# Two-layer graph network on one core: layer 1 of groups 0 to 3 in two pairs of tiles, layer 0 of groups 5 to 7 placed further forward and copied out by ScalarE

## The diff under test

Groups 0 to 3 (`PAIRED`) are worked in two halves: VectorE makes x1 of two tiles, their residual, statistics and norm, then the same for the other two, with the split of the first half between; TensorE transposes and multiplies the first half ahead of the second. Groups 4 to 7 keep all four tiles together on VectorE, with the transposes of the first pair two aggregation rows ahead of those of the second. Layer 0 of groups 5 to 7 (pairs of tiles 10 to 15) is issued before and just after the column transposes of group 0, in the banks `work`, `acc0`, `L4` and `L5`, and ScalarE copies it out behind chunks 14 and 15 of group 0 and chunks 0 to 3 of group 1. The places of ScalarE's layer 1 operations between the chunks are set anew, and two x1 buffers change places.

```diff
@@ -34,10 +35,16 @@
 TURNED = 2
-AHEAD = {1: 6, 2: 6, 3: 6}
-
-SPLIT_BEHIND = {0: (9, 12, 14), 1: (10, 13, 15), 2: (11, 14, 15), 3: (12, 15, 15), 4: (13, 15, 15), 5: (15, 15, 15),
-                6: (15, 15, 15)}
+PAIRED = 4
+
+AHEAD = {1: 5, 2: 6, 3: 6}
+
+
+SPLIT_BEHIND = {0: ((1, 4), (1, 7), (1, 9), (1, 12)), 1: ((2, 5), (2, 8), (2, 9), (2, 13)),
+                2: ((3, 7), (3, 11), (3, 12), (3, 15)), 3: ((4, 9), (4, 12), (4, 14), (4, 15)),
+                4: ((5, 13), (5, 15), (5, 13), (5, 15)), 5: ((6, 15),) * 4, 6: ((7, 15),) * 4}
+
+TAKE_BEHIND = {(0, 14): 10, (0, 15): 11, (1, 0): 12, (1, 1): 13, (1, 2): 14, (1, 3): 15}
 FINAL_ORDER = [GROUPS - 1, 0] + list(range(GROUPS - 2, 0, -1))
 RSQRT_SEED = float(0x5F1FFFF9)
@@ -86,7 +93,7 @@
         x_in = [quarter(5, 3)] + [quarter(6, e) for e in range(4)] + [quarter(0, 1), quarter(4, 1), quarter(5, 1)]
-        x1 = [spare[:, :], quarter(7, 2), quarter(0, 0), x0T[:, :], quarter(3, 1)] + x_in[EARLY:]
+        x1 = [spare[:, :], quarter(7, 2), x0T[:, :], quarter(0, 0), quarter(3, 1)] + x_in[EARLY:]
         own = [quarter(7, 3)] + [selfs[:, :]] * (GROUPS - 1)
         x1_end = list(x1)
@@ -137,7 +144,7 @@
         work = [bank("work0"), bank("work1")]
         acc0 = [bank("acc0_0"), bank("acc0_1")]
         L4, L5, T, Sb = bank("L4"), bank("L5"), bank("T"), bank("S")
-        L0_BANK = {g: work if g == 6 else [L4, L5] for g in range(GROUPS)}
+        L0_BANK = {g: work if g == 5 else acc0 if g == 6 else [L4, L5] for g in range(GROUPS)}
         L1_BANK = [L4, T, L5, L4]
         TP_BANK = [T, L5]
         END_BANKS = {GROUPS - 1: work, 0: acc0, 6: [L4, L5], 5: [T, Sb], 4: work, 3: acc0, 2: [L4, L5]}
@@ -164,6 +171,10 @@
         def uses(n):
             return [m for m in range(n + 1) if slot_of(m) == slot_of(n)]
+
+        def part(g, h):
+
+            return 2 * g + h if g < PAIRED else PAIRED + g
         block = ctx.enter_context(nc.Block())
@@ -232,10 +243,15 @@
                 nc.scalar.activation(mask8[:, o:o + CT * IW], stage[slot_of(n)], ACT.Sign, saturate=False
                                      ).then_inc(S["mask_ready"], 1)
-            def x1_high(g):
-                for p in range(2):
-                    act.wait_ge(S["tp_ready"], 2 * g + p + 1)
-                    nc.scalar.copy(x1T_hi[p][:, :], TP_BANK[p][:, :]).then_inc(S["x1hi_ready"], 1)
+            def x1_high(g, p):
+                act.wait_ge(S["tp_ready"], 2 * g + p + 1)
+                nc.scalar.copy(x1T_hi[p][:, :], TP_BANK[p][:, :]).then_inc(S["x1hi_ready"], 1)
+
+            def take_l0(n):
+                g, half = n // 2, n % 2
+                act.wait_ge(S["l0_ready"], n + 1)
+                nc.scalar.copy(l0_32[:, g * GD + half * 2 * D:g * GD + (half + 1) * 2 * D], L0_BANK[g][half][:, :]
+                               ).then_inc(S["l0_late"], 1)
             def y_high(g, tiles):
                 for k in tiles:
@@ -261,15 +277,22 @@
                     if g == GROUPS - 1 and c == CHUNKS // 2:
                         act.wait_ge(S["own_moved"], 2)
                     convert(g, c)
-                    if g >= 1:
-                        split, first, last = SPLIT_BEHIND[g - 1]
-                        if c == split:
-                            x1_high(g - 1)
-                        if c == first:
-                            y_high(g - 1, (0, 1))
-                        if c == last:
-                            y_high(g - 1, (2, 3))
-            x1_high(GROUPS - 1)
+                    if (g, c) in TAKE_BEHIND:
+                        take_l0(TAKE_BEHIND[g, c])
+                    for late in range(max(0, g - 1), min(g, GROUPS - 2) + 1):
+                        pair0, first, pair1, last = SPLIT_BEHIND[late]
+                        if pair0 == (g, c):
+                            x1_high(late, 0)
+                        if late < PAIRED and first == (g, c):
+                            y_high(late, (0, 1))
+                        if pair1 == (g, c):
+                            x1_high(late, 1)
+                        if late >= PAIRED and first == (g, c):
+                            y_high(late, (0, 1))
+                        if last == (g, c):
+                            y_high(late, (2, 3))
+            x1_high(GROUPS - 1, 0)
+            x1_high(GROUPS - 1, 1)
             y_high(GROUPS - 1, range(TPG))
             for n, g in enumerate(FINAL_ORDER[:-1]):
                 act.wait_ge(S["shift_ready"], n + 1)
@@ -311,6 +334,9 @@
                 dve.wait_ge(S["l0_ready"], 2 * g + half + 1)
                 nc.vector.tensor_copy(l0_32[:, g * GD + half * 2 * D:g * GD + (half + 1) * 2 * D],
                                       L0_BANK[g][half][:, :]).then_inc(S["l0_taken"], 1)
+
+            def tiles_of(g, h):
+                return range(2 * h, 2 * h + 2) if g < PAIRED else range(TPG)
             def degrees(g):
                 dve.wait_ge(S["s_ready"], g + 1)
@@ -368,53 +394,58 @@
                 nc.vector.scalar_tensor_tensor(out=scale, in0=rt_, scalar=5 / 4, in1=scale,
                                                op0=ALU.add, op1=ALU.mult).then_inc(done, 1)
-            def chain(g):
-
-                degrees(g)
-                x = x_in[g]
+            def residual(g, h=0):
+
+                x, tiles = x_in[g], tiles_of(g, h)
                 dve.wait_ge(S["scol_ready"], g + 1)
-                dve.wait_ge(S["l0_taken"], 2 * g + 2)
-                for k in range(TPG):
+                if g < EARLY:
+                    dve.wait_ge(S["l0_taken"], 2 * g + 2)
+                else:
+                    dve.wait_ge(S["l0_late"], 2 * (g - EARLY) + 2)
+                for k in tiles:
                     pre = l0_32[:, g * GD + k * D:g * GD + (k + 1) * D]
                     nc.vector.scalar_tensor_tensor(out=pre, in0=wnsum[:, :], scalar=scol[:, k:k + 1], in1=pre,
                                                    op0=ALU.mult, op1=ALU.add).then_inc(S["pre_ready"], 1)
                 dve.wait_ge(x_got[g], 16)
-                for k in range(TPG):
+                for k in tiles:
                     dve.wait_ge(S["pre_ready"], g * TPG + k + 1)
                     nc.vector.scalar_tensor_tensor(out=x[:, k * D:(k + 1) * D],
                                                    in0=l0_32[:, g * GD + k * D:g * GD + (k + 1) * D], scalar=0.0,
                                                    in1=x[:, k * D:(k + 1) * D], op0=ALU.max, op1=ALU.add
                                                    ).then_inc(S["u_ready"], 1)
-                for k in range(TPG):
+
+            def normed(g, h=0):
+                x, n, tiles = x_in[g], part(g, h) + 1, tiles_of(g, h)
+                a, b = tiles[0], tiles[-1] + 1
+                for k in tiles:
                     dve.wait_ge(S["u_ready"], g * TPG + k + 1)
                     nc.vector.bn_stats(stats[:, k * BN:(k + 1) * BN], x[:, k * D:(k + 1) * D]).then_inc(S["st_ready"], 1)
-                for k in range(TPG):
+                for k in tiles:
                     dve.wait_ge(S["st_ready"], g * TPG + k + 1)
                     nc.vector.bn_aggr(mv[:, 2 * k:2 * k + 2], stats[:, k * BN:(k + 1) * BN]).then_inc(S["mv_ready"], 1)
-                dve.wait_ge(S["mv_ready"], (g + 1) * TPG)
-                inv_std(mv[:, :].rearrange("p (k c) -> p c k", c=2)[:, 1, :], rstd[:, :], TPG, SCALE, EPS,
+                dve.wait_ge(S["mv_ready"], g * TPG + b)
+                inv_std(mv[:, 2 * a:2 * b].rearrange("p (k c) -> p c k", c=2)[:, 1, :], rstd[:, a:b], b - a, SCALE, EPS,
                         S["rstd_ready"])
-                dve.wait_ge(S["rstd_ready"], g + 1)
+                dve.wait_ge(S["rstd_ready"], n)
                 if g == 2:
+                    dve.wait_ge(S["l0_ready"], 2 * TURNED)
+                elif g == 3:
                     dve.wait_ge(S["row0_ready"], 2)
-                elif g == 3:
-                    dve.wait_ge(S["l0_ready"], 2 * TURNED)
                 elif g == 4:
                     dve.wait_ge(S["row_ready"], 3)
-                for k in range(TPG):
+                for k in tiles:
                     nc.vector.tensor_scalar(x1[g][:, k * D:(k + 1) * D], x[:, k * D:(k + 1) * D],
                                             mv[:, 2 * k:2 * k + 1], rstd[:, k:k + 1], ALU.subtract, ALU.mult
                                             ).then_inc(S["x1_ready"], 1)
-            def split_x1(g):
-                for p in range(2):
-                    dve.wait_ge(S["x1hi_ready"], 2 * g + p + 1)
-                    nc.vector.tensor_tensor(x1T_lo[p][:, :], TP_BANK[p][:, :], x1T_hi[p][:, :], ALU.subtract
-                                            ).then_inc(S["x1lo_ready"], 1)
-
-            def take_l1(g):
-                for k in range(TPG):
+            def split_x1(g, p):
+                dve.wait_ge(S["x1hi_ready"], 2 * g + p + 1)
+                nc.vector.tensor_tensor(x1T_lo[p][:, :], TP_BANK[p][:, :], x1T_hi[p][:, :], ALU.subtract
```

(168 more changed lines are left out.)

## The computation

```python
# x: (4096, 256) f32; adj: (4096, 4096) int32, 0 or 1, about one in 1024 set
s   = adj @ x[:, 0]                                  # zeroed where a row of adj is empty
l0  = relu(x @ w_self.T + s[:, None] * w_neigh.sum(1)[None, :])
x1  = layernorm(x + l0)
agg = (adj > 0) @ x1 / max(degree, 1)
l1  = relu(concat(x1 @ W_self + b_self, agg @ W_nb + b_nb) @ W_comb + b_comb)
out = layernorm(x1 + l1)
```

## Baseline

| what | value |
|---|---|
| time, median of 3 runs (lowest, highest) | 360.93 us (360.05 to 363.81) |
| the profiled execution: its time, its span | 360.97 us, 359.2 us |
| TensorE matmuls busy | 340.4 us (95%) |
| VectorE busy | 202.6 us (56%) |
| ScalarE busy | 166.3 us (46%) |
| read from HBM, written | 76.24 MB, 4.19 MB |
| granted TensorE clock, mean | 0.994 |

### One profiled run, no edit

One profiled execution on the slowest core, in us unless ns is written; L12 is line 12 of the kernel. 1 busy time (PEld: TensorE's weight loads), 2 busy tenths in 40 slices (PEclk: granted clock), 3 DMA queues, 4 the chain that ended last, 5 costly groups with the idle time before them and its releaser, 6 DMA issues.

```text
span 359.2 us, 6862 instructions
## 1 busy us (share of the span) xinstructions
PE 340.4 (95%) x2775; PEld 268.6 (75%) x2775; DVE 202.6 (56%) x759; ACT 166.3 (46%) x205; POOL 13.8 (4%) x26
## 2 busy tenths in 40 slices
PE   7988969989999999999999999999999999999992
PEld 4765645756857867876896788678877888888882
DVE  3435694775946746625905650466015999461965
ACT  1435878979697766575673663200011224220200
POOL 8000000000000000000000210000000000000000
PEclk9999998999999999999999999999999999999999
DMA  7999999999999959996994893000000112200110
GB/s 274 410 387 410 410 407 410 404 408 411 407 409 384 388 177 330 343 322 229 328 347 162 292 348 125 1 2 2 0 2 2 59 60 88 89 32 29 47 44 29
DMA packets 23855, 80.88 MB, mean 225 GB/s; under 512 B 2720, under 2 KB 3376, under 8 KB 23824
## 3 DMA queue, kind: packets, MB, share of 16 engines
q1 hardware_dynamic: 21456, 72.16, 52.9%
q0 software_dynamic: 2368, 8.28, 6.1%
HBM read 76.24 MB, written 4.19 MB: 224 GB/s over the span
## 4 chain that ended last, share of the span: by engine, by line
PE 72%; DMA 19%; DVE 4%; ACT 3%; issue 0%; SPq 0%; DVEq 0%
PE work L685 36%; DMA arena<-adjT_dram 19%; PE acc L685 10%; PE L L733 8%; PE L L685 6%; PE T L733 3%; PE S L669 2%; PE T L685 2%; PE S L685 2%; ACT mask L232 2%; PE T L678 1%; PE work L623 1%; PE L L718 1%; PE T L718 1%; DVE yhl L379 0%
## 5 line engine op out<-in xcount | busy, mean ns | idle before, releaser
L685 PE MATMUL work<-yhl,mask 128*128 128x256 f16 x1312 | 147.0, 273 | 0.0
L685 PEld LDWEIGHTS work<-yhl,mask 128*128 128x128 fp8e4 x1312 | 128.4, 98 | 16.4
L232 ACT ACTIVATE mask<-arena 128x1024 fp8e4<-128x1024 int32 x95 | 98.7, 1055 | 47.3 <-DMA arena<-adjT_dram 47.1
L685 PE MATMUL acc<-yhl,mask 128*128 128x256 f16 x384 | 44.4, 273 | 0.0
L685 PEld LDWEIGHTS acc<-yhl,mask 128*128 128x128 fp8e4 x384 | 37.1, 98 | 6.6 <-issue 2.5
L232 ACT ACTIVATE mask<-mask 128x1024 fp8e4<-128x1024 int32 x33 | 34.2, 1055 | 11.1 <-DMA mask<-adjT_dram 11.1
L413 DVE TENSOR_TENSOR x1T_lo<-T,x1T_hi 128x512 f16<-128x512 f32 x8 | 5.5, 692 | 56.3 <-ACT x1T_hi L238 56.3
L278 ACT ACTIVATE mask<-mask,shift,rstd 128x256 f32<-128x256 f32 x20 | 10.4, 589 | 38.8 <-DVE shift L573 38.8
L420 DVE SCALAR_TENSOR_TENSOR yhl<-L,yhl 128x256 f16<-128x256 f32 x24 | 10.2, 424 | 23.8 <-ACT yhl L244 23.7
L669 PE MATMUL S<-mask,xs 128*32 128x512 fp8e4 x256 | 19.2, 382 | 4.4 <-ACT mask L232 4.4
L238 ACT CAST x1T_hi<-T 128x512 f16<-128x512 f32 x8 | 4.6, 577 | 39.4 <-PE T L718 39.4
(11 more groups left out here) (138 smaller groups left out, 353.6 us busy)
## 6 DMA issues: line engine op xcount, KB each, us to landing
arena<-adjT_dram SPq DMA_DIRECT2D x95, 512.0 KB, 7.1
mask<-adjT_dram SPq DMA_DIRECT2D x33, 512.0 KB, 8.2
mask<-xtile_dram POOLq DMA_DIRECT2D x7, 512.0 KB, 7.1
mask<-xT_dram POOLq DMA_DIRECT2D x6, 512.0 KB, 19.2
out_dram<-mask SPq DMA_DIRECT2D x10, 256.0 KB, 2.1
mask<-xtile_dram SPq DMA_DIRECT2D x1, 512.0 KB, 4.0
mask<-wc_dram POOLq DMA_DIRECT2D x1, 512.0 KB, 14.5
out_dram<-spare SPq DMA_DIRECT2D x2, 256.0 KB, 2.4
```

Source lines behind the costliest of these rows:

```text
L232: nc.scalar.activation(mask8[:, o:o + CT * IW], stage[slot_of(n)], ACT.Sign, saturate=False).then_inc(S["mask_ready"], 1)
L685: last = mm(dst, mask8[:, o:o + P], yhl[:, (2 * j + part) * D:(2 * j + part + 1) * D], start=(clear and part == 0), stop=(stop and part == ...
```

## On the chip

New time over old: 1.0337, so slower.

The change made the kernel slower: 374.15 us median (373.25 to 379.47) against 361.38 us for the kernel before on the same chips, 12.8 us more. One of the four runs, 379.47 us, was in the chip's slower state (granted clock 0.963); without it the median is 373.83 us, and the ratio of the others is 1.0337 (95% interval 1.0264 to 1.0410). The forecast was 365.5 us, 360.5 to 369.5. The profiled execution took 374.48 us, its span is 372.7 us, 13.5 us over the span before; matmuls are busy for 343.1 us of it (340.4 before). TensorE has the same 2775 matmuls as before, so the time is in gaps and in a lower clock.

The account below looks back on a forecast made before the run. TensorE was taken to set the pace, busy 95% of the span. Being 1.7 us behind after group 1's sums plus 4 for groups 1 to 3 made 5.7, less about 1 for overlap: 365.5 us, range 360.5 to 369.5.

Parts of the forecast that it names:

- TensorE has no slack from group 4 on: Whole span: TensorE busy 95%, without a gap from group 4; only its position after layer 1 of group 3, about 134.0 us, counts.
- Little to win: 5.1 us of gaps: Groups 0 to 2: gaps ended by a transpose or first layer 1 product, 2.6 + 1.7 + 0.8 = 5.1 us, may be won.
- 1.7 us behind at the end of group 1's sums: Group 1's sums: end at 69.7 us against 68.0 before, counting 3.5 us of layer 0 products still to do.
- ScalarE 7 us late at chunk 4 of group 1: Group 1, masks: six copies of 0.6 us bring ScalarE to chunk 4 near 55 instead of 48, regaining 0.2 us a chunk.
- The first pair starts over 2 us sooner, at 49.2 us: Group 0: first pair at 49.2 instead of 51.6, most of 5.1 us won, 357.5 us; over 1% faster given 0.14.
- Each group idles 2 to 3 us between its pairs: Groups 1 to 3: TensorE, with 2.6 us of products and 0.7 of sums in groups 1 and 2, idles 2 to 3 us.
- VectorE's norm of the second pair behind the first split: Between pairs: VectorE norms the second pair after the first's split, 3.4 us, then transpose, 1.7 us of layer 1 and 0.7 split.
- Groups 1 to 3 together about 4 us: Groups 1 to 3: idling less old gaps, together with the late ScalarE, about 1 + 0.5 + 2.5 = 4 us more.
- Less about 1 us for overlap that I can't place: Final sum: about 1 us taken off 5.7 for overlapped work, with no place named.

## Afterwards

### Why the prediction had the side right and the size wrong

The main cause of the 12.8 us is that the change leaves TensorE waiting at new hand-overs ahead of group 4, and it has two parts, each measured by itself over the kernel before on the same chip.

- The pairing alone, with layer 0 in its old places, cost 9.75 us (370.22 against 360.47 us): TensorE has nothing to do between the two pairs, and in that run its clock fell to half behind the wait in every group. With the pairs taken out of groups 2 and 3 the cost was 1.1 us (362.68 against 361.57), so about 8.6 us of it sit in the two groups in which TensorE had almost no gap before. With the pairs kept and two aggregation rows moved into the place of the wait in these groups, the cost was 3.7 us (365.24 against 361.57), 6.1 less.
- The forward layer 0 alone, without pairs, cost 8.8 us (369.24 against 360.47). With its six copies on VectorE, and ScalarE's first layer 1 operations placed to fit, the cost was 1.8 us (363.33 against 361.57), so 7.0 us of it are ScalarE held up; how much is the copies and how much the places is not shown.

How far TensorE was behind the kernel before at the end of layer 1 of each group, read from one profile of each (where layer 0 products are done sooner, the 3.6 us that the kernel before still has to do are taken off in group 0), and how much longer the whole span was:

| kernel | group 0 | 1 | 2 | 3 | span |
|---|---|---|---|---|---|
| changed | 2.2 | 7.3 | 8.4 | 13.2 | 13.5 |
| pairs alone | 0.1 | 1.9 | 4.6 | 9.5 | 9.6 |
| pairs alone, in groups 0 and 1 only | 0.1 | 2.0 | 1.1 | 1.1 | 1.1 |
| pairs alone, two rows between them in groups 2 and 3 | 1.2 | 3.2 | 2.4 | 4.0 | 4.0 |
| forward layer 0 alone | -3.0 | 9.5 | 8.6 | 8.6 | 8.8 |
| forward layer 0 alone, copies on VectorE | 0.2 | 3.0 | 2.1 | 2.1 | 2.2 |

The two parts overlap: together they cost 12.8 us and not 18.5, and either of them added to the other cost 4 to 5 us of span (13.5 against 9.6 and 8.8). The likely place is group 1. With layer 0 forward and no pairs, TensorE waited 3.7 us there for the first layer 1 product, and the first twelve products, at half speed, took 2.5 us more than at full speed, 6.2 in all; in the changed kernel, where ScalarE rounds the first pair behind an earlier chunk, neither stands there. No run moved that rounding alone.

Point by point:

- *TensorE has no slack from group 4 on, and the change is worth what its position at the end of layer 1 of group 3 is worth.* Right: 13.2 us behind there, 13.5 at the end of the span, and the two agree within 0.3 us in all six rows above.
- *Little to win: 5.1 us of gaps.* Right that it was little, and less came: the waits ahead of transposes fell from 4.3 us to 1.9 in all, and the one of 0.8 ahead of the products of group 2 went, but one of 1.40 came ahead of those of group 0.
- *1.7 us behind at the end of group 1's sums.* This step failed. The sums ended near 72.2 us (the next instruction at 72.59 less its wait of 0.39), not at 69.7; for the kernel before, with the layer 0 products it still had to do counted in, it is 68.0. That is 4.2 us behind. At the end of layer 1 of group 0 it was 2.2; up to 1.4 of that is spread between executions, since four kernels with the same program up to the first moved product reached it at 41.48, 41.84, 42.48 and 42.92 us (the last is the changed kernel). The rest came in the sums of group 1, paced by late masks: 4.15 us (68.44 to 72.59) where they had taken 1.8 (62.68 to 64.49). The forecast had ScalarE 7 us late at chunk 4 of group 1 and catching up 0.2 us a chunk, 2.2 by the last one. It was 8.8 us late there (55.92 against 47.11) and made good 1.2, as it waited 2.0 us for the inputs of group 0's layer 1 operations (0.9 in the kernel before).
- *The first pair starts over 2 us sooner, at 49.2 us* (the way to a faster kernel). It was transposed at 57.35 us, behind the moved products and a late mask; with layer 0 put back it was at 49.46.
- *Each group idles 2 to 3 us between its pairs.* Nearly: 1.81, 1.81 and 0.56 + 2.35 us in groups 1, 2 and 3. Group 0, for which the sum had no such term, idled 0.73 + 2.18.
- *The reason given was VectorE's norm of the second pair behind the first split.* Only half. With that norm moved ahead in group 3, the kernel took 373.77 us, no different from the changed kernel; ScalarE reached the rounding of the second pair just as late, behind two outputs of layer 1 and two chunks.
- *Groups 1 to 3 together about 4 us.* This is the larger step that failed. From the end of group 1's sums to the end of layer 1 of group 3 they cost 13.2 - 4.2 = 9.0 us: 3.1, 1.0 and 4.9, against 1, 0.5 and 2.5. The clock was not in the sum at all, though the kernel before already had a stretch at 0.83 beside its gaps of 1.3 to 1.7 us: the second pair's products took 4.3 us in group 1 (87.47 to 91.76) and 4.2 in group 3 (142.91 to 147.08) instead of 2.6, together 3.3 us. Group 3 was charged 2.5 us for 2.9 us of waits and 1.6 of clock.
- *Less about 1 us for overlap that I can't place.* No row stood behind it, and nothing in the traces answers to it.

The range's upper end, 369.5, lies 4 us above the forecast; the clock (3.3 us) and the late end of group 1's sums (2.5 us more than counted) go beyond that together.

### What to carry to other kernels

Splitting a batch in two to start its first half sooner doubles the number of hand-overs between engines; count for each of them what the bottleneck engine does meanwhile, and keep independent work back for the second one as well. Price a new wait on TensorE with the products behind it at half speed as well as with its own length. And a copy handed to an in-order engine that looks idle half of the time also brings that engine the wait for its producer: here 2.68 and 2.14 us for copies of 0.58 and 0.59.

### What the hardware showed that I had not expected

- A wait of 1.8 to 2.4 us can cost nearly its own length again, 1.6 to 1.7 us of slower products. In the changed kernel the clock fell behind the waits of groups 1 and 3 (1.81 and 2.35 us) and not behind the equal one of group 2 (1.81) nor behind that of group 0 (2.18); in the run with layer 0 in its old places it fell behind all four (for groups 1 to 3 the granted clock was 0.83, 0.87 and 0.83 at 80 to 90, 110 to 120 and 140 to 150 us). The Trainium skill, "TensorE: Matmul & The Clock Gate", Part 1, calls the number of slow matmuls at the start of a kernel variable from run to run. These profiles show a like spread behind waits inside the kernel, between kernels with nearly the same waits.
- The clock can fall later than the wait: the products of group 3 started 0.21 to 0.24 us apart for four starts in the run with layer 0 back (from 139.09 us) and only then 0.43, in the changed kernel 0.40 and 0.43 from the first.
- Seven stages of 512 KB did not cover ScalarE's delay: the transfers fell from 407 GB/s (40 to 70 us, before) to 294 in the changed kernel and 310 with the forward layer 0 alone, and came to 372 with the copies on VectorE.
